# Four-layer graph network: edges of layers 2 and 3 padded to 128 rows per node block

### What is the reference?

```python
x = _layernorm(x + _L0_gnn_ref(x, edge_index, ...))            # 16 Chebyshev terms
# second layer: gate of each edge, summed by source node
gate = jax.nn.silu(edge_attr @ W1.T + b1) @ W2.T + b2
adapt_logit = jnp.sum(emb[atom_z[src]] * (emb[atom_z[dst]] @ adaptW.T), axis=-1, keepdims=True)
msg = (gate + adapt_logit) * h[dst] * (cw * node_mult[dst])[:, None]
agg = jax.ops.segment_sum(msg, src, num_segments=N)
tot = jax.ops.segment_sum(node_mult[dst], src, num_segments=N)
# third layer: row of (source node, relation), summed by destination node
msg = h2[src, rel_type] * norm
agg = jax.ops.segment_sum(msg, dst, num_segments=N)
x = _layernorm(x + _L3_gnn_ref(x, src, dst, W, b))             # graph convolution
```

### Which lines change?

The edges of a block are padded to a multiple of 128 instead of 512. The stages still work on groups of four tiles, but each tile may belong to another block, so the number of groups falls from 452 to 417, and every tile has its own entry in `block_of`, its own part of the PSUM tile and its own addition. The places of `sorted2` get the layout of `sorted1`, which takes three more small VectorE operations for each group of the sort. The clearing of `sorted1` goes in 53 transfers of 32 tiles instead of 76 of 24, and the build reads 2 blocks of records ahead instead of 12. Parts of the diff that only declare semaphores and tables are left out.

```diff
@@ -28,10 +28,9 @@
 R = 40
 Z, EM = 119, 32
 NR = 8
-SLOTS = G * P
-NGS = 452
-
-FILL = 24
+NGS = 417
+
+FILL = 32
 AHEAD = 4
 R1 = R + 3
 TWO = R1 + R
@@ -41,11 +40,12 @@
 UW = D + 1 + EM
 MW = D + 1
 MANY = 16.0
-assert NGS >= (P * T + NB * (SLOTS - 1)) // SLOTS and NGS % 4 == 0
+assert NGS * G >= T + NB and NGS % 4 == 1
 assert NG % 4 == 0 and GC * NC == T and NC % 2 == 0
 
 TW = 2048
-NT = (NGS + AHEAD) * G
+NT = 1696
+assert NT >= (NGS + AHEAD) * G and NT % FILL == 0
 BK = 2 * NB
 H16 = 16
 NH = T // H16
@@ -113,7 +113,7 @@
     u_table = dram("u_table", (NP, UW), F32)
     r_table = dram("r_table", (NP * NR, D), F32)
     sorted1 = dram("sorted1", (P * TW, R1), F32)
-    sorted2 = dram("sorted2", ((NGS + AHEAD) * SLOTS, R2), F32)
+    sorted2 = dram("sorted2", (P * TW, R2), F32)
 
     def strip32(j):
         return counts[:, :, bass.ds(j * P, P)].rearrange("s p c -> p s c")
@@ -134,7 +134,7 @@
         weight = sb("weight", [P, T], F32)
         lane = sb("lane", [P, T, 2], BF16)
         place2 = sb("place2", [P, T], I32)
-        block_of = [sb(f"block_of{n}", [P, NGS + AHEAD], I32) for n in (1, 2)]
+        block_of = [sb(f"block_of{n}", [32, NT], I32) for n in (1, 2)]
         x_sb = sb("x_sb", [P, NB, D], F32)
         outdeg = sb("outdeg", [P, NB], F32)
         many = sb("many", [1, 1], I32)
...
@@ -259,7 +261,7 @@
                 with sp.Fori(0, NT // FILL) as j:
                     sp.dma_start(rows[:, bass.ds(j * (FILL * R1), FILL * R1)], blank).then_inc(s_clear, 16)
                 sp.wait_ge(s_fill, 4)
-                sp.dma_start(sorted2.rearrange("(p r) f -> p (r f)", p=P),
+                sp.dma_start(sorted2.rearrange("(p r) f -> p (r f)", p=P)[:, 0:NT * R2],
                              fill2[:, :, :].rearrange("p r f -> p (r f)")).then_inc(s_clear2, 16)
                 sp.dma_start(x_sb[:, :, :], h["x"]).then_inc(s_xin, 16)
                 sp.wait_ge(s_xin, 16)
@@ -483,19 +485,19 @@
                 step(nc.vector.tensor_tensor_scan(scan1[:, :], one, cnt[:, :], 0.0, ALU.mult, ALU.add))
                 step(nc.vector.tensor_copy(first[:, :], scan1[:, NB - 1:NB]))
                 dve.wait_ge(s_mat, 1)
-                step(nc.vector.tensor_scalar(tall_i[:, 0:1], first[:, :], float(SLOTS - 1), None, ALU.add))
-                step(nc.vector.tensor_scalar(tall_i[:, 1:2], found[1][0:NB, 128:129], float(SLOTS - 1), None, ALU.add))
-                step(nc.vector.tensor_scalar(tall_i[:, 2:], found[1][0:NB, 0:NB], float(SLOTS - 1), None, ALU.add))
+                step(nc.vector.tensor_scalar(tall_i[:, 0:1], first[:, :], float(P - 1), None, ALU.add))
+                step(nc.vector.tensor_scalar(tall_i[:, 1:2], found[1][0:NB, 128:129], float(P - 1), None, ALU.add))
+                step(nc.vector.tensor_scalar(tall_i[:, 2:], found[1][0:NB, 0:NB], float(P - 1), None, ALU.add))
                 step(nc.vector.tensor_copy(before[:, :], found[1][0:NB, 64:64 + NB]))
-                step(nc.vector.tensor_scalar(tall_i[:, :], tall_i[:, :], 9, None, ALU.logical_shift_right))
+                step(nc.vector.tensor_scalar(tall_i[:, :], tall_i[:, :], 7, None, ALU.logical_shift_right))
                 step(nc.vector.tensor_copy(tall[:, :], tall_i[:, :]))
                 step(nc.vector.tensor_scalar(tall[:, 0:1], tall[:, 0:1], 1.0, None, ALU.max))
                 dve.sem_inc(s_tab, 1)
                 step(nc.vector.tensor_tensor_scan(scan2[:, :], one, tall[:, 2:], 0.0, ALU.mult, ALU.add))
                 step(nc.vector.tensor_tensor(start2[:, :], scan2[:, :], tall[:, 2:], ALU.subtract))
-                step(nc.vector.scalar_tensor_tensor(start2[:, :], start2[:, :], float(SLOTS), before[:, :], ALU.mult, ALU.add))
+                step(nc.vector.scalar_tensor_tensor(start2[:, :], start2[:, :], float(P), before[:, :], ALU.mult, ALU.add))
                 dve.wait_ge(s_mat, 2)
-                step(nc.vector.tensor_scalar(base1[:, :], found[1][0:NB, 192:193], float(SLOTS), None, ALU.mult))
+                step(nc.vector.tensor_scalar(base1[:, :], found[1][0:NB, 192:193], float(P), None, ALU.mult))
                 step(nc.vector.tensor_tensor(ends[:, :], found[1][0:NB, 192:194], tall[:, 0:2], ALU.add))
                 step(nc.vector.scalar_tensor_tensor(start1[:, :], scan1[:, :], base1[:, :], cnt[:, :], ALU.add, ALU.subtract))
                 step(nc.vector.tensor_tensor(start2[:, :], start2[:, :], start1[:, :], ALU.subtract))
@@ -544,8 +546,20 @@
                     nc.vector.tensor_tensor(row[:, u, :], low[:, v, :], high[:, v, :], ALU.bitwise_or).then_inc(s_row, 1)
 
                 def place_for_2(g, v):
-                    nc.vector.tensor_tensor(place2[:, bass.ds(g * G, G)], pl[:, v, :],
-                                            red[:, v, :, 1:2].rearrange("p j o -> p (j o)"), ALU.add).then_inc(s_place2, 1)
+                    nc.vector.tensor_tensor(pl2[:, v, :], pl[:, v, :], red[:, v, :, 1:2].rearrange("p j o -> p (j o)"),
+                                            ALU.add).then_inc(s_pl2, 1)
+
+                def parts_for_2(g, v):
+                    dve.wait_ge(s_pl2, g + 1)
+                    nc.vector.tensor_scalar(high2[:, v, :], pl2[:, v, :], P - 1, 11, ALU.bitwise_and,
+                                            ALU.logical_shift_left).then_inc(s_high2, 1)
+                    nc.vector.tensor_scalar(low2[:, v, :], pl2[:, v, :], 7, None, ALU.logical_shift_right).then_inc(s_low2, 1)
+
+                def name_row_for_2(g, v):
+                    dve.wait_ge(s_high2, g + 1)
+                    dve.wait_ge(s_low2, g + 1)
+                    nc.vector.tensor_tensor(place2[:, bass.ds(g * G, G)], low2[:, v, :], high2[:, v, :], ALU.bitwise_or
+                                            ).then_inc(s_place2, 1)
 
                 advance(0, 0)
 
@@ -558,16 +572,20 @@
                     sum_picked(g, u % 2)
                     if late:
                         high_part(g - 1, (u + 1) % 2)
+                        place_for_2(g - 1, (u + 1) % 2)
                     mark(g + 2, (u + 2) % U)
                     if late:
                         name_row(i if u else i - 1, g - 1, (u + U - 1) % U, (u + 1) % 2)
-                        place_for_2(g - 1, (u + 1) % 2)
+                        parts_for_2(g - 1, (u + 1) % 2)
+                        name_row_for_2(g - 1, (u + 1) % 2)
                 loop(dve, body)
                 g, u, v = NG - 1, U - 1, (NG - 1) % 2
                 place(g, v)
                 high_part(g, v)
+                place_for_2(g, v)
                 name_row(NG // U - 1, g, u, v)
-                place_for_2(g, v)
+                parts_for_2(g, v)
+                name_row_for_2(g, v)
                 dve.wait_ge(s_place2, NG)
 
 
...
@@ -630,12 +648,15 @@
             @block.tensor
             def _(pe):
                 pe.wait_ge(s_tab, 1)
+                nc.tensor.matmul(ps[0:NB, 0:1], lower[0:NB, 0:NB], scan[:, JB - 1:JB], start=True, stop=True
+                                 ).then_inc(s_mat, 1)
+                pe.wait_ge(s_tab, 2)
                 for n in range(2):
-                    mm = nc.tensor.matmul(ps[:, 512 * n:512 * n + GS], ones[0:NB, :], ended[n][:, :], start=True, stop=True)
+                    for lo in range(0, NT, BANK):
+                        hi = min(lo + BANK, NT)
+                        mm = nc.tensor.matmul(ps[0:BLK, n * 2048 + lo:n * 2048 + hi], ones[0:NB, 0:BLK], ended[n][:, lo:hi],
+                                              start=True, stop=True)
                 mm.then_inc(s_mat, 1)
-                pe.wait_ge(s_tab, 2)
-                nc.tensor.matmul(ps[0:NB, 1024:1025], lower[0:NB, 0:NB], scan[:, JB - 1:JB], start=True, stop=True
-                                 ).then_inc(s_mat, 1)
                 pe.wait_ge(s_tab, 3)
                 for b in range(KB):
                     mm = nc.tensor.matmul(ps[:, 1536 + b * 32:1536 + b * 32 + LOAD], row_of[:, b * P:(b + 1) * P], load[:, :],
...
@@ -661,20 +679,18 @@
                 step(v.tensor_copy(both_i[:, :, :], both[:, :, :]))
                 step(v.tensor_scalar(both_i[:, :, :], both_i[:, :, :], 7, None, ALU.logical_shift_right))
                 step(v.tensor_copy(both[:, :, :], both_i[:, :, :]))
-                step(v.tensor_scalar(last[:, :], ends[:, 0:1], float(G), -1.0, ALU.mult, ALU.add))
+                step(v.tensor_scalar(last[:, :], ends[:, 0:1], -1.0, None, ALU.add))
                 step(v.tensor_scalar(first_tile[:, :], both[:, 0, :], last[:, :], None, ALU.min))
                 step(v.scalar_tensor_tensor(last_tile[:, :], both[:, 1, :], -1.0, first_tile[:, :], ALU.add, ALU.max))
                 step(v.scalar_tensor_tensor(n_pairs[:, :], last_tile[:, :], 1.0, first_tile[:, :], ALU.add, ALU.subtract))
                 step(v.tensor_tensor_scan(scan[:, :], ones[0:NB, 0:JB], n_pairs[:, :], 0.0, ALU.mult, ALU.add))
                 dve.sem_inc(s_tab, 1)
```

(103 more changed lines are left out.)

### What does the profiler show before the change?

One profiled execution on the slowest core, in us unless ns is written; L12 is line 12 of the kernel. 1 busy time (PEld: TensorE's weight loads), 2 busy tenths in 40 slices (PEclk: granted clock), 3 DMA queues, 4 the chain that ended last, 5 costly groups with the idle time before them and its releaser, 6 DMA issues. The chain is left out here.

```text
span 12042.8 us, 250915 instructions
## 1 busy us (share of the span) xinstructions
PE 8717.8 (72%) x68869; PEld 7294.0 (61%) x68870; DVE 6077.5 (50%) x22963; ACT 2474.5 (21%) x7481; POOL 7071.8 (59%) x7563
## 2 busy tenths in 40 slices
PE   5888888655555499999998799999997433333336
PEld 4666666411111299999998688888884333333326
DVE  7444444388888755555553356666663222222232
ACT  1333333244444200000000122222221000000000
POOL 2777777544445567666001277777771577777750
PEclk9999999966666699999997555555555555555557
DMA  4111111144443398989885222222223111111133
GB/s 171 33 33 32 33 33 32 44 145 149 151 143 133 121 268 263 265 265 265 265 259 157 53 51 51 51 50 51 51 51 32 29 21 21 21 21 21 21 35 116
DMA packets 939602, 1205.82 MB, mean 100 GB/s; under 512 B 557709, under 2 KB 752702, under 8 KB 932558
## 3 DMA queue, kind: packets, MB, share of 16 engines
q1 hardware_dynamic: 395362, 815.18, 22.6%
q0 software_dynamic: 220704, 159.52, 9.1%
q10 hardware_dynamic: 323406, 229.86, 6.4%
HBM read 894.03 MB, written 309.92 MB: 100 GB/s over the span
## 5 line engine op out<-in xcount | busy, mean ns | idle before, releaser
L1100 PE MATMUL acc<-parts,cbuf 128*128 128x144 bf16 x36015 | 2264.5, 227 | 140.3 <-DVE parts L1178 140.2
L1100 PEld LDWEIGHTS acc<-parts,cbuf 128*128 128x128 fp8e4 x36015 | 2262.0, 98 | 142.8 <-issue 142.8
L1359 POOL DMA_INDIRECT got<-u_table,ring x1808 | 1718.4, 950 | 569.6 <-issue 436.9
L1359 POOL DMA_INDIRECT got<-r_table,ring x1808 | 1714.1, 948 | 561.1 <-issue 518.4
L299 POOL DMA_INDIRECT sorted<-record_s,row_s x1616 | 1609.4, 996 | 704.6 <-issue 699.8
L1718 PE MATMUL sum<-got,onehot 128*128 128x48 f32 x3616 | 868.1, 415 | 1430.2 <-issue 1005.3
L1718 PEld LDWEIGHTS sum<-got,onehot 128*128 128x128 f32 x3616 | 805.3, 328 | 1493.1 <-issue 1046.1
L2179 POOL DMA_INDIRECT sorted<-record2c,row2c x1232 | 1180.8, 958 | 519.0 <-issue 387.0
L834 PE MATMUL acc_b<-at_dst,at_src 128*128 128x512 bf16 x2272 | 897.7, 557 | 771.1 <-DVE at_dst L945 293.1
L834 PEld LDWEIGHTS acc_b<-at_dst,at_src 128*128 128x128 bf16 x2272 | 281.5, 124 | 1387.8 <-issue 1357.0
L945 DVE TENSOR_SCALAR at_dst<-lanes_b,doff,ends_b 128x512 bf16<-128x512 f16 x2272 | 1012.8, 446 | 0.0
(11 more groups left out here) (315 smaller groups left out, 13992.3 us busy)
## 6 DMA issues: line engine op xcount, KB each, us to landing
cbuf<-strips SPq DMA_DIRECT2D x784, 784.0 KB
counts<-wide_b ACTq DMA_DIRECT2D x98, 768.0 KB
counts<-wide_b ACTq DMA_DIRECT2D x49, 1024.0 KB
sorted<-fill_s SPq DMA_DIRECT2D x76, 516.0 KB
rec_b<-sorted SPq DMA_DIRECT2D x114, 344.0 KB
rec<-sorted SPq DMA_DIRECT2D x456, 86.0 KB
strips<-narrow_b ACTq DMA_DIRECT2D x12, 3136.0 KB, 13.4
record_s<-in_attr ACTq DMA_DIRECT2D x404, 80.0 KB, 2.5
```

Source lines behind the costliest of these rows:

```text
L1100: mm = nc.tensor.matmul(acc[u][:, 0:W3], cbuf[:, u, s * P:(s + 1) * P], parts[:, slot, s, :], start=(s == 0), stop=(s == NB - 1))
L1359: pool.indirect_dma_start(out=got[:, slot, j, :], out_offset=None, in_=table, in_offset=bass.IndirectOffsetOnAxis(ap=ring[:, ring_slot, j: ...
```

### How fast was the old version?

| | |
|---|---|
| median of 3 runs | 12047.03 us (12041.91 to 12052.48) |
| the profiled execution | 12045.87 us, span 12042.8 us |
| mean granted clock of TensorE | 0.732 |
| TensorE matmul busy | 8717.8 us (72%) |
| VectorE busy | 6077.5 us (50%) |
| GpSimd busy | 7071.8 us (59%) |

### What did the forecast say?

GpSimd's gathers were taken to bound both edge stages, in layer 1 together with TensorE. The sum was 12047 - 176 - 175 + 42 + 28 + 5 - 25 = 11746 us, range 11680 to 11850.

### What happened to the run time?

The edit saved 2.6% of the run time.

| | before | after |
|---|---|---|
| median | 12044.47 us (12041.36 to 12052.48) | 11730.18 us (11724.27 to 11740.82) |
| span of the profiled execution | 12042.8 us | 11728.2 us |
| ratio | | 0.9742 (0.973 to 0.9753) |

The change saves 314 us. (In the busy digits of the page before, layer 1 fills slices 23 to 31 and layer 2 slices 32 to 39.) The first and last start of a stage's main line (the source view) give the share of each stage, in us of the profiled executions; the last column is what the prediction held for it.

A forecast was written before the change was run, and what follows sets the result against it.

The forecast's parts named there:

- 35 groups less at 5.02 us in layer 1, 176 us, and 175 us in layer 2: Both edge stages: 140 gathers fewer in each save 176 us in layer 1 and 175 us in layer 2.
- 42 us given back in layer 1: Layer 1: three more additions and loads of four block numbers cost 0.1 us a group, 42 us in all.
- GpSimd and TensorE bound layer 1 together: Layer 1: groups 5.02 us apart, the pace of four gathers, with no idle time on TensorE either.
- The rival: Layer 1: additions and register loads in series with TensorE's sum, 417 us more, ending near 12120 us; chance of slower 0.04.
- 28 us in the sort: Sort: one more small VectorE operation in the 5.22 us closed loop delays marks by 0.07 us in 404 groups.
- 5 us for the wider tables: Tables: their greater width costs some 5 us.
- 25 us back from the smaller clearing and the shorter lead: Clearing of the records and lead of the build: making both smaller gives back some 25 us.
- Nothing for the loop of the build: Loop of the build: no term in the prediction, so a change of 0 us.

### Why the prediction of 11746 us was right, and which of its terms were not

The kernel took 11730.18 us, within the range of 11680 to 11850 us. The main cause is the one that the prediction named: GpSimd starts the gathers of both edge stages one after the other at 1.255 us each, and 140 gathers fewer in each stage are 351 us. With the padding to 512 rows put back, and only the lead of the build changed with it, the two stages took 2285.6 and 2285.8 us instead of 2090.1 and 2091.3 us.

The page of the Trainium skill "DMA: Bandwidth & Descriptors", section "SWDGE vs HWDGE vs iDMA", says that for transfers issued from GpSimd the descriptors are computed by software on GpSimd, a pair for each DMA operation. The trace agrees in that the time on GpSimd went with the number of gathers and not with the bytes: 948 ns with rows of 324 bytes in layer 1, 950 ns with rows of 192 bytes in layer 2.

- **35 groups less at 5.02 us in layer 1, 176 us, and 175 us in layer 2.** Right. Measured were 190.5 and 179.3 us. About 12 us on top in layer 1 come from a slow tail that the prediction did not have: the kernel before ended the stage with more groups of blank rows only, whose gathers all read row 0 of the table. When those blank records pointed to 128 different rows instead, the gathers of layer 1 kept the full pace, the stage of the kernel before took 2268.9 instead of 2280.6 us, and the kernel 24 us less.
- **42 us given back in layer 1 by three more additions a group and the loads of block numbers.** Wrong, nothing was given back. With the padding to 512 rows put back, so with 453 groups and four additions each, layer 1 took 5.0 us more than with 452 groups and one addition, which is the price of four gathers. The additions went into VectorE's idle time: its waits for the sums ahead of them fell from 323.8 to 48.0 us over the stage, and the wait for the gathered rows stayed, 1.25 us in the timeline.
- **GpSimd and TensorE bound layer 1 together.** Nearly right. With three gathers a group instead of four (a single run, which leaves a quarter of the stage's edges out) the stage fell only from 2090.1 to 2022.7 us, so the loop between VectorE and TensorE comes 3% behind GpSimd.
- **The rival: the additions and loads end up in series with the sums on TensorE, over 1 us a group, and the kernel ends near 12120 us.** It did not happen: in the whole of layer 1 TensorE's loads for the sums idled 6.1 us, 2.9 of them for the messages of VectorE. In the timeline three of the four additions have no wait ahead of them.
- **28 us in the sort, for one short operation that delays the marks of each of the 404 groups by 0.07 us.** Right to the microsecond: 28.9 us. The marks of a group, the work of TensorE on them and the next marks form a closed loop. With this operation of VectorE moved behind the marks the sort took 2108.2 us again, and the kernel 30 us less.
- **5 us for the wider tables, 25 us back from the smaller clearing and the shorter lead.** The tables took 70.6 us instead of 63.1, 7.5 us more. The shorter lead gave 18.5 us (28.2 to 9.7 us from the first read of the build to its first chunk), and reading 12 blocks ahead again cost about that much. The clearing gave nothing: the first write starts at 213.0 us in both. The clearing was over by 160 us, when VectorE, busy without a break, had no place ready yet.
- **Nothing for the loop of the build,** for which the prediction had no term. Wrong, and the largest loss: it took 40 us more (1643.3 to 1683.6 us). Neither the padding (1673.6 us with it put back) nor the lead (1680.2 us with 12 blocks read ahead) nor the layout of the second table (1649.8 us in the kernel before) explains it. 28 of the 40 us lie in the twelve waits of ScalarE behind the saves of the strips, 22 of them in its first load of registers there, which took 10.4 instead of 8.5 us. The larger block tables, which stand in SBUF through the build, are a suspect that is left, and that is argued, not shown; the cause stays open.

So the sum came within 16 us partly by luck, because errors cancelled: 56 us too little gain in layer 1 and 4 in layer 2 stand against 40 us of unforeseen loss in the build and a saving of 9 us ahead of it that did not come.

### What carries over to other kernels?

Where one engine issues the transfers of a stage one by one, count the transfers: padding removed is worth its number of transfers times the pace, and more small operations on an engine that waits for those transfers cost nothing as long as they finish before the next wait ends (here three additions of 0.2 us a group). A short operation in a closed loop between two engines costs its full start-to-start time in every turn (0.07 us in 404 turns); behind the operation that the other engine waits for it costs nothing. Give padding rows different harmless addresses instead of one, and check that the rows of one gather really differ.

### What was not expected of the hardware?

A gather of 128 rows took GpSimd 0.95 us, with a gap of 0.30 us behind it, whether the rows had 192 or 324 bytes. Gathers of row 0, 128 times each, were slow: at the end of layer 1 in the kernel before, they came 1.76 us apart instead of 1.25 over the last 20, with the DMA engines 85 to 94% busy at 32 to 37 GB/s, where different rows need 21 to 24% at 51 GB/s. Gathers of another single row kept 1.26 us in layer 2, with the DMA engines busy 99%. A load of registers from a table in SBUF took ScalarE 3.7 us as a rule and 8.5 to 10.4 us while 3136 KB were being saved. And the loop of the build changed by 2% in kernels that have the same work in it, with the difference mostly behind those twelve saves.
